# Softmax denominators summed onto every partition, with reciprocals from ScalarE and VectorE

**Trace summary.** How to read it: one execution, slowest core, us unless ns; L and a number is a source line. 1 busy time by engine, 2 the same in 40 slices (tenths; PEclk the granted TensorE clock), 3 DMA queues, 4 the chain that set the end, 5 groups by cost and what they waited for, 6 DMA issues and landing times. The chain is left out here.

```text
span 2126.6 us, 37849 instructions
## 1 busy us (share of the span) xinstructions
PE 1998.2 (94%) x12417; PEld 1729.7 (81%) x12417; DVE 1217.2 (57%) x2549; ACT 899.6 (42%) x1694; POOL 570.9 (27%) x911
## 2 busy tenths in 40 slices
PE   5998599999999999999999997599978999999997
PEld 4876488888888888888888886588867998889996
DVE  4998355555555555555555553454426666666664
ACT  3543243343433434333333332333115666666663
POOL 2555110111111111111111110310453454545552
PEclk9999699999999999999999997699998999999999
DMA  4343412111120111212112110765358888888884
GB/s 118 129 139 111 160 36 70 35 69 43 61 69 35 69 37 66 69 35 69 35 68 69 35 41 1 207 199 180 90 129 229 225 226 225 229 224 220 222 225 79
DMA packets 145519, 243.19 MB, mean 114 GB/s; under 512 B 43073, under 2 KB 96513, under 8 KB 140353
## 3 DMA queue, kind: packets, MB, share of 16 engines
q1 hardware_dynamic: 125840, 197.86, 30.4%
q0 software_dynamic: 19632, 44.75, 9.6%
HBM read 189.49 MB, written 53.06 MB: 114 GB/s over the span
## 5 line engine op out<-in xcount | busy, mean ns | idle before, releaser
L613 POOL TENSOR_TENSOR rs<-var,aminus_half 128x4 f32<-128x4 f32 (+2 forms) x128 | 129.0, 1008 | 935.4 <-DVE var L916 935.4
L730 PE MATMUL proj_ps<-aw_hi,hn 128*128 (+2 forms) x768 | 248.6, 405 | 19.3 <-DVE aw_lo L899 16.9
L730 PE MATMUL proj_ps<-aw_hi,o_t 128*128 (+3 forms) x768 | 250.9, 408 | 2.3 <-DVE o_t L951 2.3
L1880 PE MATMUL egu_ps<-ext_hi,ew_hi 128*128 128x256 f32 x840 | 242.0, 288 | 3.6 <-DVE ext_lo L1943 3.6
L1880 PE MATMUL egu_ps<-ext_hi,ew_lo 128*128 128x256 f32 x840 | 238.2, 284 | 0.0
L1880 PE MATMUL egu_ps<-ext_lo,ew_hi 128*128 128x256 f32 x840 | 236.6, 282 | 0.0
L730 PE MATMUL kv_ps<-aw_hi,hn 128*92 (+1 forms) x1024 | 191.6, 285 | 4.2 <-DVE aw_lo L899 4.2
L730 PEld LDWEIGHTS proj_ps<-aw_hi,hn 128*128 128x128 f32 (+1 forms) x768 | 136.6, 186 | 47.0 <-issue 20.6
L1880 PEld LDWEIGHTS egu_ps<-ext_hi,ew_hi 128*128 128x128 f32 x840 | 158.4, 189 | 14.7 <-issue 10.7
L1928 DVE TENSOR_TENSOR ew_lo<-eraw,ew_hi 128x896 fp32r<-128x896 f32 x120 | 130.7, 1089 | 68.1 <-ACT ew_hi L1822 68.1
L730 PEld LDWEIGHTS proj_ps<-aw_hi,o_t 128*128 128x128 f32 (+1 forms) x768 | 134.9, 185 | 33.6 <-DVE o_t L951 2.6
(11 more groups left out here) (222 smaller groups left out, 4914.7 us busy)
## 6 DMA issues: line engine op xcount, KB each, us to landing
hn<-normed_t SPq DMA_DIRECT2D x32, 1472.0 KB, 6.9
eraw<-in_L_ffn_w SPq DMA_DIRECT2D x120, 224.0 KB, 2.9
eraw<-in_L_ffn_w SPq DMA_DIRECT2D x120, 192.0 KB, 3.9
eraw<-in_L_ffn_w SPq DMA_DIRECT2D x90, 256.0 KB, 4.7
sxt<-normed_t SPq DMA_DIRECT2D x8, 1472.0 KB, 7.4
normed_t<-ht POOLq DMA_DIRECT2D x16, 512.0 KB, 4.0
normed_t<-fht SPq DMA_DIRECT2D x16, 512.0 KB, 4.3
xin<-in_x SPq DMA_DIRECT2D x16, 460.0 KB
```

Source lines behind the costliest of these rows:

```text
L613: pool.tensor_tensor(rs[0:R, s, :], var[0:R, s, :], minus_half[0:R, :], ALU.pow)\
L730: mm = pe.matmul(out, lhs, rhs, start=start and n == 0, stop=stop and n == len(pairs) - 1)
L1880: mm = pe.matmul(gu_ps[:, m, k, :], lhs, rhs[:, i, c, :], start=c == 0 and q == 0, stop=c == KC - 1 and q == 2)
```

**Starting point.**

- median of 3 runs: 2126.44 us (2125.54 to 2126.56)
- profiled execution, own time / span: 2128.3 us / 2126.6 us
- TensorE matmul busy: 1998.2 us, 94%
- VectorE busy: 1217.2 us, 57%
- ScalarE busy: 899.6 us, 42%
- GpSimd busy: 570.9 us, 27%
- from 760 to 1180 us: TensorE, VectorE, ScalarE busy: 416.91, 230.43, 163.21 us of 420
- granted TensorE clock in that stretch: 1.00

**Task.**

```python
q = jnp.einsum('btc,chd->bthd', x_q, Wq)     # x_q: 128 sequences of 23 tokens, 512 wide
k = jnp.einsum('btc,chd->bthd', x_q, Wk)
v = jnp.einsum('btc,chd->bthd', x_q, Wv)
q, k = _qk_norm(q), _qk_norm(k)
k, v = jnp.repeat(k, 4, axis=2), jnp.repeat(v, 4, axis=2)
logits = jnp.einsum('bqhd,bkhd->bhqk', q, k) / np.sqrt(128)
attn = jax.nn.softmax(logits, axis=-1)
out = jnp.einsum('bhqk,bkhd->bqhd', attn, v)
h = h + out.reshape(B, Tq, -1) @ Wo
```

**Modification.** The column of ones grows to 128 columns and becomes the stationary operand, so that two matmuls leave a group's 368 denominators on all 128 partitions; the transposes that spread them go. ScalarE takes Ln of the denominators and Exp of the negated result, with one table set preloaded ahead of the stage. VectorE multiplies that guess with the denominators, subtracts 2 and multiplies by the guess, which gives a Newton step with its sign reversed; the sign is taken back where the output is added to h, by a subtraction. Output tile 0 waits for groups 0 and 1, tile 1 for group 2, tile 2 for group 3, where tile 0 waited for all four.

```diff
@@ -456,6 +456,7 @@
         scratch = sb("scratch", [P, 2 * WPART])
         squares = scratch[:, 0:QW]
         rden = scratch[:, QW:QW + REP * GT]
+        newton = sb("newton", [P, REP * GT])
         o_norm = scratch[:, QW + REP * GT:QW + 2 * REP * GT]
         normed = sb("normed", [P, 2, QW])
@@ -471,8 +472,7 @@
         o_t = sb("o_t", [P, 2, REP, WT], F32R)
         ident_b = sb("ident_b", [GT, GT], BF16)
         mask = sb("mask", [GT, REP, GT], BF16)
-        ones = sb("ones", [GT, 2], F32R)
-        rden_col = sb("rden_col", [GT, REP])
+        ones = sb("ones", [GT, P], F32R)
         kv_ps = ctx.enter_context(nc.psum_tensor("kv_ps", [P, GPW, 2 * HD], F32))
         proj_ps = ctx.enter_context(nc.psum_tensor("proj_ps", [P, 2, DIM], F32))
         turn_ps = ctx.enter_context(nc.psum_tensor("turn_ps", [P, 2, DIM], F32))
@@ -505,9 +505,10 @@
         p_lo_done = sem("p_lo_done")
         pv_done = sem("pv_done")
         den_done = sem("den_done")
+        ln_den_done = sem("ln_den_done")
+        guess_done = sem("guess_done")
+        residual_done = sem("residual_done")
         rden_ready = sem("rden_ready")
-        rden_spread = sem("rden_spread")
-        rden_taken = sem("rden_taken")
         o_norm_ready = sem("o_norm_ready")
         o_hi_done = sem("o_hi_done")
         o_lo_done = sem("o_lo_done")
@@ -616,6 +617,7 @@
 
         @block.scalar
         def _(act):
+            act.preload_act_table_set("natural_log_exp_and_others")
             for n, (c, half) in enumerate(FIRST_PARTS):
                 cols = slice(half * WPART, half * WPART + WPART)
                 act.wait_ge(first_in[n % RAWS], 32 * (n // RAWS + 1))
@@ -657,11 +659,13 @@
                     act.wait_ge(normalised, 4 * f + K + 1)
                     act.copy(v[:, 0], kv_ps[0:GT, :, HD:2 * HD]).then_inc(v_hi_done, 1)
 
-                def take_reciprocals(g):
-                    act.wait_ge(rden_spread, 4 * r + g + 1)
+                def guess_reciprocals(g):
+                    act.wait_ge(den_done, 4 * r + g + 1)
                     if g or not first_step(rear):
-                        act.wait_ge(o_norm_ready, 4 * r + g)
-                    act.copy(rden[:], den_ps[:, 0:REP * GT]).then_inc(rden_taken, 1)
+                        act.wait_ge(rden_ready, 4 * r + g)
+                    act.activation(rden[:], den_ps[:, 0:REP * GT], ACT.Ln).then_inc(ln_den_done, 1)
+                    act.wait_ge(ln_den_done, 4 * r + g + 1)
+                    act.activation(rden[:], rden[:], ACT.Exp, scale=-1.0).then_inc(guess_done, 1)
 
                 def out_high(g):
                     act.wait_ge(o_norm_ready, 4 * r + g + 1)
@@ -689,21 +693,21 @@
                     square(0)
                 if rear:
                     exponent(2)
-                    take_reciprocals(0)
+                    guess_reciprocals(0)
                     out_high(0)
                     exponent(3)
-                    take_reciprocals(1)
+                    guess_reciprocals(1)
                     out_high(1)
                 if front:
                     square(K)
                 if rear:
-                    take_reciprocals(2)
+                    guess_reciprocals(2)
                     out_high(2)
                 if front:
                     square(2)
                     turned_high(0)
                 if rear:
-                    take_reciprocals(3)
+                    guess_reciprocals(3)
                     out_high(3)
                 if front:
                     square(3)
@@ -803,26 +807,13 @@
                         pe.wait_ge(o_norm_ready, 4 * r + g)
                     hi, lo = p_hi[:, g % 2, :], p_lo[:, g % 2, :]
 
-                    for n in range(REP):
-                        head = slice(n * GT, n * GT + GT)
-                        mm = products(den_ps[0:GT, REP * GT + 2 * n:REP * GT + 2 * n + 2],
-                                      ((hi[:, head], ones[:]), (lo[:, head], ones[:])), True, True)
-                    mm.then_inc(den_done, 1)
+                    products(den_ps[:, 0:REP * GT], ((ones[:], hi), (ones[:], lo)), True, True).then_inc(den_done, 1)
                     products(o_ps[:, 0:REP * GT], ((v[:, 0, g, :], hi), (v[:, 0, g, :], lo), (v[:, 1, g, :], hi)),
                              True, True).then_inc(pv_done, 1)
 
-                def spread(g):
-
-                    pe.wait_ge(rden_ready, 4 * r + g + 1)
-                    for n in range(REP):
-                        mm = pe.transpose(den_ps[:, n * GT:n * GT + GT],
-                                          rden_col[:, n:n + 1].broadcast_to([GT, P]), ident[0:GT, 0:GT])
-                    mm.then_inc(rden_spread, 1)
-
                 def output(j):
                     R = ROWS[j]
-                    if j == 0:
-                        pe.wait_ge(o_lo_done, 4 * r + 4)
+                    pe.wait_ge(o_lo_done, 4 * r + j + 2)
                     if j < 2 and front:
 
                         pe.wait_ge(normalised, 4 * f + 3 + j)
@@ -847,8 +838,6 @@
                     scores(2)
                 if front:
                     keys_values(0, range(0, 1))
-                if rear:
-                    spread(0)
                 if front:
                     keys_values(0, range(1, KC))
                     keys_values(1)
@@ -857,8 +846,6 @@
                     scores(3)
                 if front:
                     keys_values(2, range(0, 1))
-                if rear:
-                    spread(1)
                 if front:
                     keys_values(2, range(1, KC))
                     keys_values(3)
@@ -866,16 +853,12 @@
                     attended(2)
                 if front:
                     query(1, range(0, 2))
-                if rear:
-                    spread(2)
                 if front:
                     query(1, range(2, KC))
                 if rear:
                     attended(3)
                 if front:
                     turn(0)
-                if rear:
-                    spread(3)
                 if front:
                     query(2)
                     turn(K)
@@ -932,18 +915,20 @@
                     dve.tensor_tensor(v[:, 1], kv_ps[0:GT, :, HD:2 * HD], v[:, 0].bitcast(F32), ALU.subtract)\
                         .then_inc(v_lo_done, 1)
 
-                def reciprocals(g):
-                    dve.wait_ge(den_done, 4 * r + g + 1)
-                    if g or not first_step(rear):
-                        dve.wait_ge(rden_spread, 4 * r + g)
-                    dve.reciprocal(rden_col[:], den_ps[0:GT, REP * GT:REP * GT + 2 * REP:2]).then_inc(rden_ready, 1)
+                def refine(g):
+                    dve.wait_ge(guess_done, 4 * r + g + 1)
+                    dve.tensor_tensor(newton[:], den_ps[:, 0:REP * GT], rden[:], ALU.mult).then_inc(residual_done, 1)
+                    dve.wait_ge(residual_done, 4 * r + g + 1)
+                    dve.scalar_tensor_tensor(newton[:], newton[:], 2.0, rden[:], ALU.subtract, ALU.mult)\
+                        .then_inc(rden_ready, 1)
 
                 def divide(g):
+                    refine(g)
                     dve.wait_ge(pv_done, 4 * r + g + 1)
-                    dve.wait_ge(rden_taken, 4 * r + g + 1)
+                    dve.wait_ge(rden_ready, 4 * r + g + 1)
                     if g or not first_step(rear):
                         dve.wait_ge(o_lo_done, 4 * r + g)
-                    dve.tensor_tensor(o_norm[:], o_ps[:, 0:REP * GT], rden[:], ALU.mult).then_inc(o_norm_ready, 1)
+                    dve.tensor_tensor(o_norm[:], o_ps[:, 0:REP * GT], newton[:], ALU.mult).then_inc(o_norm_ready, 1)
 
                 def out_low(g):
                     dve.wait_ge(o_hi_done, 4 * r + g + 1)
@@ -968,29 +953,24 @@
                     tile = h_sb[0:R, bass.ds((rear[0] % TURNS_HEAD) * TPU + rear[1] * TPW + j, 1), :]\
                         .rearrange("p a n -> p (a n)")
                     dve.wait_ge(out_done, TPW * r + j + 1)
-                    dve.tensor_tensor(tile, proj_ps[0:R, (j + 1) % 2, :], tile, ALU.add).then_inc(h_added, 1)
+                    dve.tensor_tensor(tile, tile, proj_ps[0:R, (j + 1) % 2, :], ALU.subtract).then_inc(h_added, 1)
 
                 if rear:
                     probs_low(0)
                     probs_low(1)
                 if front:
                     sums(0)
-                if rear:
-                    reciprocals(0)
                 if front:
                     normalise(0)
                 if rear:
                     probs_low(2)
                     divide(0)
                     out_low(0)
-                    reciprocals(1)
                     probs_low(3)
                     divide(1)
                     out_low(1)
                 if front:
                     sums(K)
-                if rear:
-                    reciprocals(2)
                 if front:
                     normalise(K)
                 if rear:
...
```

(2 more changed lines are left out.)

**Effect.** Change in run time: +5.4%.

The changed kernel takes 2241.23 us (median of 4 runs, 2234.05 to 2243.48) against 2126.50 us: ratio 1.0536, 95% interval 1.052 to 1.0552. It is 114.7 us slower. The shortest of its four runs had a mean granted TensorE clock of 0.969, the other three 0.966.

What follows compares the result with a forecast made beforehand. Beside TensorE, each group's wait for the previous group's division on VectorE was taken as the bound. Terms 0.7 + 0.5 + 1.1 + 1.15, about 3.5 us a step, 112 us in 32 steps, gave 2238 us, range 2205 to 2272.

Steps and rivals of the forecast that it cites:

- The rival of the forecast: Attention stage: the chain hides behind projections, TensorE saves about 0.6 us a group, giving about 2040 us; faster had 0.06.
- two terms: First and second intervals between groups' products: growth from 4.98 us to 5.7 and 5.5, counted as 0.7 and 0.5.

**Why the prediction was right.**

The cause of the 114.7 us is that two dependent VectorE operations, the Newton step, were put into the chain that runs from one group's denominators to the next group's products. With them left out, so that the division takes ScalarE's guess as it is, and the rest of the change kept, the kernel took 2077.15 us, 2.2% less than before the change; with two such operations a group put back in VectorE's idle time, where nobody waits for them, it took 2078.39 us. So the Newton step in the chain costs 164 us (2077.15 to 2241.23), and the rest of the change gives back about 48.

- **TensorE is relieved, and the relief is real.** The prediction gave 0.60 to 0.34 us for the denominators and took 0.32 us off for the transposes. The denominators take 0.33 us now, and TensorE's busy time fell by 62.9 us. The rival of the forecast (about 2040 us) built on this. Without the Newton step it shows in part: 31.95 us a step instead of 33.21, where the rival needed about 2.7 us less; TensorE then still waits about 0.2 and 0.3 us for the division in two groups and 0.55 us for the last normalisation.
- **The chain is longer than the projections that hid it.** The prediction let the division end 5.5 us after the group's start and made the three intervals 5.7, 5.5 and 5.45 us; they are 5.87, 5.68 and 5.40, where 4.98, 4.99 and 4.35 stood. In one step the division ended 5.72 us after the first group's start and 5.26 us after the third's. TensorE reports 135.6 us of waits for the division.
- **The last normalisation moves along.** VectorE took its operations in the program's order, so the fourth group's Newton step delays the normalisation that lets output tile 1 start. The prediction moved its end from 8.66 to about 9.8 us behind the fourth group, 1.15 us a step; in one step it ended at 9.59. From the fourth group to the next step's first it is 0.95 us (18.90 to 19.85), with 54.7 us of waits in the profile.
- **The sum.** The prediction had 3.5 us a step, 112 us; a step grew by 3.59 us (33.21 to 36.80). Times the 31 intervals from one step to the next that is 111 us. That the time came out so close is partly luck. Within a step two terms were about 0.2 us too small (0.89 and 0.69 us were measured for 0.7 and 0.5) and one 0.2 us too large (0.95 for 1.15). Between the steps, two things that were not in the sum cancel in part: six steps with a lower TensorE clock cost 1.5 us each, about 9 us, and the last step, in which no front stands beside the rear, loses 2.0 us between its first and fourth groups (14.70 to 16.67) but gives back 4.9 us behind them: its last addition to h began 16.70 us after the fourth group (1309.37 to 1326.07) and now begins 11.83 us after it (1430.02 to 1441.85). Most of that is the finer wait of tile 0, which there starts 1.67 instead of 5.39 us after the fourth group.
- **One link was charged too evenly.** The prediction let the chain run through Ln and Exp in every group. A third pass of 0.5 us on ScalarE, put between Exp and the Newton step, cost only 0.89 us a step, not 2.0, and 27.9 us in all: in the first, third and fourth group the guess is ready before VectorE's queue comes to it. In one step of the profile the third group's Newton operation began at 796.28, behind a normalisation that had waited 1.12 us for GpSimd, while Exp had ended at 794.54.
- **The output's finer waits bring little in a full step.** The prediction said that they do not help since the normalisation binds. With tile 0 waiting for all four groups again the kernel took 2256.52 us, 15.3 more; an undisturbed step grew by only 0.2 to 0.3 us though tile 0 starts about 2 us later, and much of the rest is four more steps with a lower clock and the last step.
- **One table.** The prediction assumed that one activation table serves the loop. The Trainium skill's page "ScalarE: Activation LUTs", section "Table sets: the hidden batching unit", says that one set holds both Exp and Ln. The trace agrees: the stage has one table load, of 1.28 us at 215.03, ahead of its steps, and in these Exp begins 0.50 us after Ln (783.87 to 784.37).

**What to carry to other kernels.**

Price an operation by the chain that it stands in, not by its engine's load: VectorE had room, 251.50 us busy of 420, and still two operations of about 0.54 us a group cost 164 us (2077.15 to 2241.23), while idle places in the same queue took the same work for about 1 us (2078.39). When work is taken off the engine that bounds the kernel, look at once for the wait that it comes to next; here TensorE alone needs no more than 4.47 us from the second group to the third (without the Newton step, with no wait recorded), and the chain takes 5.68. In an in-order queue read what stands ahead of an operation before blaming what feeds it.

**What the hardware showed that was not expected.**

TensorE's clock fell to its lower level in some steps, behind a long wait. In the changed kernel tile 1 began at 919.23 after a wait of 1.78 us, and the rows are the granted clock of 3 us behind it and of the stretch that follows (length, TensorE busy, clock, DMA share, GB/s):

```profile
919.80:922.80 3.00, 3.00 (x9) 0.50 0.00 0
923.50:928.00 4.50, 4.50 (x25) 1.00 0.00 0
```

0.50 is 1.2 of 2.4 GHz. Six of the 31 steps ahead of the last show it in the changed kernel, behind waits of 1.76 to 1.78 us at tile 1. Five of them are 1.5 us longer (38.3 instead of 36.8 us); the sixth leads into the last step and takes 36.83 us, where the same step without the Newton step is 1.5 us shorter than the others (30.43 against 31.95). With tile 0 waiting for all four groups again it is ten steps, behind waits of 2.01 to 2.15 us at tile 0. All of these lie in the part from the fourth group to the next step's first. Without the Newton step, where the waits in full steps stay under 0.9 us, the clock stays at 1.00 in all of them. Most steps with waits as long, 1.74 to 1.82 us in the changed kernel, keep the full clock; what picks the steps stays open.

Where TensorE waits for the division anyway, the lower clock cost nothing. With a third ScalarE pass put into the chain, 13 such stretches lie in the 31 steps, nine of them behind waits of 1.55 to 1.66 us in front of a group's products. Six steps in which the clock fell behind the third group's products still took 37.7 us, the median; they have no wait in front of the fourth group's products, where the other steps have about 1.5 us.

In one step of the changed kernel a dependent VectorE operation begins 0.56 to 0.64 us after the one before it (785.19, 785.75, 786.39), one that does not read its result, of the same length, 0.45 us after it (784.74 to 785.19). The two Newton operations put 1.20 us into the chain (785.19 to 786.39); by 0.45 us each, an estimate from these rows, they would take 0.90.
